# A decoder layer: the prologue with split loads, inner slots split straight from PSUM, and parts of the second and third unit projected at other places

**Profile.** One profiled execution on the slowest core, in us unless ns is written; L12 is line 12 of the kernel. 1 busy time (PEld: TensorE's weight loads), 2 busy tenths in 40 slices (PEclk: granted clock), 3 DMA queues, 4 the chain that ended last, 5 costly groups with the idle time before them and its releaser, 6 DMA issues.

```text
span 534.0 us, 10800 instructions
## 1 busy us (share of the span) xinstructions
PE 509.2 (95%) x3612; PEld 442.8 (83%) x3612; DVE 429.9 (81%) x920; ACT 307.8 (58%) x845; POOL 268.4 (50%) x216
## 2 busy tenths in 40 slices
PE   4699999999999999999999999999999969999994
PEld 4588888888888888888888888888888836879794
DVE  4878888888888888888888888888888968877585
ACT  4455756565666566656665665567556623625632
POOL 2445755484558455745574557456645625112020
PEclk9989999999999999999999999999999999999999
DMA  8093020002001100200020002000000020000001
GB/s 290 40 360 139 1 83 3 21 1 86 18 3 23 64 21 0 74 14 21 2 85 0 21 2 85 1 20 2 1 2 2 0 80 1 1 1 22 20 1 39
DMA packets 5591, 22.05 MB, mean 41 GB/s; under 512 B 545, under 2 KB 1825, under 8 KB 4002
## 3 DMA queue, kind: packets, MB, share of 16 engines
q1 hardware_dynamic: 5538, 21.38, 11.1%
HBM read 20.33 MB, written 1.05 MB: 40 GB/s over the span
## 4 chain that ended last, share of the span: by engine, by line
PE 90%; DVE 3%; issue 1%; ACT 1%; POOL 0%; POOLq 0%; DVEq 0%; ACTq 0%
PE ps L279 51%; PE ps L334 5%; PE ps L367 4%; PE ps L344 3%; PE ps L381 3%; PE ps L383 3%; PE ps L382 3%; PE ps L479 3%; PE ps L390 3%; PE ps L335 2%; PE ps L456 2%; PE ps L368 1%; PE ps L352 1%; PE ps L358 1%; PE ps L346 1%; PE ps L324 1%
## 5 line engine op out<-in xcount | busy, mean ns | idle before, releaser
L1225 POOL TENSOR_TENSOR rot<-rot,con 128x512 f32<-128x512 f32 x64 | 82.0, 1281 | 75.9 <-ACT rot L596 72.1
L596 ACT ACTIVATE rot<-ps 64x512 f32<-64x512 f32 x128 | 76.0, 594 | 47.6 <-DVE rot L857 46.1
L279 PE MATMUL ps<-xh,wh 128*128 128x256 f32 x256 | 79.2, 309 | 6.5 <-DVE wl L945 6.5
L279 PE MATMUL ps<-xl,wh 128*128 128x256 f32 x256 | 73.2, 286 | 0.0
L279 PE MATMUL ps<-xh,wl 128*128 128x256 f32 x256 | 73.2, 286 | 0.0
L1246 POOL TENSOR_TENSOR rstd<-ss,con 128x4 f32<-128x4 f32 x32 | 32.6, 1019 | 78.6 <-DVE ss L919 78.6
L647 ACT ACTIVATE sq<-ps 128x512 f32<-128x512 f32 x32 | 19.1, 598 | 76.0 <-PE ps L383 76.0
L279 PEld LDWEIGHTS ps<-xh,wh 128*128 128x128 f32 x256 | 49.6, 194 | 11.9 <-DVE xl L959 6.5
L888 DVE RECIPROCAL enzT<-cum 128x256 f32<-128x256 f32 x32 | 56.1, 1753 | 1.1
L279 PE MATMUL ps<-wh,xh 128*128 128x512 f32 x128 | 55.5, 434 | 0.2 <-POOL wl L1250 0.2
L622 ACT ACTIVATE ee<-ps,nmx 128x64 f32<-128x64 f32 x128 | 38.5, 312 | 25.6 <-DVE nmx L900 25.6
(11 more groups left out here) (151 smaller groups left out, 1502.5 us busy)
## 6 DMA issues: line engine op xcount, KB each, us to landing
wraw<-w_pairs SPq DMA_DIRECT2D x7, 1088.0 KB, 4.9
woraw<-wo_pairs SPq DMA_DIRECT2D x8, 256.0 KB, 2.6
ctxf<-ctx_feat SPq DMA_DIRECT2D x1, 2048.0 KB, 8.7
ctxt<-ctx_tok SPq DMA_DIRECT2D x1, 2048.0 KB, 13.2
acc<-x_tok SPq DMA_DIRECT2D x1, 1024.0 KB, 9.1
w1raw<-w SPq DMA_DIRECT2D x1, 1024.0 KB, 15.2
rot<-w SPq DMA_DIRECT2D x1, 1024.0 KB, 4.9
ctxf<-x_feat SPq DMA_DIRECT2D x1, 768.0 KB, 7.3
```

What stands on the lines that cost most here:

```text
L279: mm = pe.matmul(o, a, b, start=first and n == 0, stop=last and n == len(ops) - 1)
L596: return act.activation(o, i, ACT.Copy)
L1225: po.tensor_tensor(heads(dst[:, :]), heads(src[:, :]), sin2, ALU.mult).then_inc(done, 1)
```

**Old kernel.**

| what | value |
|---|---|
| median of 3 runs (lowest, highest) | 538.6 us (537.37, 539.66) |
| the profiled execution: its own time, span of its trace | 535.87 us, 534.0 us |
| busy share of the span: TensorE, VectorE, ScalarE, GpSimd | 95%, 81%, 58%, 50% |
| TensorE's share of the chain of work that ended last | 90% |
| start of the first matmul | 6.53 us |
| start of the first slot scores (unit 0) | 25.59 us |
| start of the scores of unit 1, of unit 2 | 36.49 us, 49.44 us |
| mean granted TensorE clock | 0.995 |

**Task.**

```python
q = rope(hs @ Wq.T)  ; k = rope(hs @ Wk.T)          # 16 heads of 128
v = hs @ Wv.T        ; g = hs @ Wg.T
s = clip(hs @ Ws1.T @ Ws2.T + bs2, -32, 32)         # 64 slots per head
es = exp(s)          ; enz = exp(-cumlogsumexp(s))  # = 1 / cumsum(es) along time
A = where(causal, q @ k.T * DK ** -0.5, 0)
ok = enz * (A @ es)  ; qv = softmax(ok)
W2 = where(causal, (qv * enz) @ es.T, 0)
o = W2 @ v
x = layernorm(x + (rmsnorm(o) * g * sigmoid(g)) @ Wo.T)
```

**Change tried.** The constants come in two transfers, cosine and sine ahead of the weights of v and g, and the inputs of the last three batches in two, the second batch by itself. ScalarE writes the high part of the inner slots from PSUM straight into s1, and VectorE makes the remainder from PSUM in one operation, in place of a full copy in SBUF, a cast and a subtraction. On TensorE the slots of unit 0 move between the two halves of its vg projection; the inner slots of batch 1 and the q projection of unit 1 come ahead of the scores of unit 0, and the inner slots of batches 2 and 3 move into the first step. VectorE takes the last inputs' remainder into the first step, behind the clip, and the last inner slots' remainder behind the reciprocal at its end; GpSimd's part of the remainders goes to VectorE.

```diff
-        S1_CHUNKS = ((6, slice(0, T)), (6, slice(T, 2 * T)), (7, slice(2 * T, 4 * T)))
+        S1_CHUNKS = ((6, slice(0, T)), (7, slice(T, 2 * T)), (7, slice(2 * T, 4 * T)))
...
                 sp.dma_start(raw_tiles[:, :, W_K], by_tile[:, :, W_K]).then_inc(ld_w, 16)
                 sp.dma_start(ws1_raw, ws1).then_inc(ld_ws1, 16)
+                sp.dma_start(con[:, C_COS:C_TRI], consts[:, C_COS:C_TRI]).then_inc(ld_cos, 16)
                 sp.dma_start(raw_tiles[:, :, W_VG], by_tile[:, :, W_VG]).then_inc(ld_wv0, 16)
                 sp.dma_start(wraw[:, W_S:W_END], w_pairs[0][:, W_S:W_END]).then_inc(ld_wv0, 16)
+                sp.dma_start(con[:, C_TRI:C_END], consts[:, C_TRI:C_END]).then_inc(ld_con, 16)
+                sp.dma_start(xraw[:, :, T:2 * T], x_feat[:, :, T:2 * T]).then_inc(ld_x1, 16)
+                sp.dma_start(xraw[:, :, 2 * T:B * T], x_feat[:, :, 2 * T:B * T]).then_inc(ld_xr, 16)
                 sp.dma_start(mrow[:, :, :], mask).then_inc(ld_mask, 16)
-                sp.dma_start(con[:, :], consts).then_inc(ld_con, 16)
-                sp.dma_start(xraw[:, :, T:B * T], x_feat[:, :, T:B * T]).then_inc(ld_xr, 16)
                 sp.dma_start(vec[:, :], vectors).then_inc(ld_vec, 16)
                 sp.dma_start(woraw[:, :, :], wo_pairs[0]).then_inc(ld_wo, 16)
                 sp.dma_start(acc[:, :, :], x_tok).then_inc(ld_xt, 16)
-                sp.wait_ge(x_ok, 2)
-                sp.wait_ge(s1_ok, 4)
-                sp.wait_ge(s1_last, 2)
+                sp.wait_ge(x_ok, 3)
                 sp.dma_start(ctxf[:, :, :, :], ctx_feat).then_inc(ld_tail, 16)
...
                 project_k(0)
                 pe.wait_ge(ws1_ok, 1)
                 slot_inner(0)
+                project_vg(0, 0)
+                pe.wait_ge(s1_ok, 2)
+                slots(0)
+                project_vg(0, 1)
                 pe.wait_ge(ld_con, 16)
                 pe.wait_ge(mval_ok, 1)
-                pe.matmul(ps[:, 7, 0:B], ones[0:1, :], mval[:, :], start=True, stop=True).then_inc(pe_valid, 1)
-                for tt in range(TT):
-                    project_vg(0, tt)
-                pe.wait_ge(s1_ok, 2)
-                slots(0)
+                pe.matmul(ps[:, 5, 0:B], ones[0:1, :], mval[:, :], start=True, stop=True).then_inc(pe_valid, 1)
+                pe.wait_ge(x_ok, 2)
+                slot_inner(1)
+                project_q(1)
+                pe.wait_ge(valid_ok, 1)
                 scores(0)
-                pe.wait_ge(x_ok, 2)
-                pe.wait_ge(s1_full, 1)
-                slot_inner(1)
-                pe.wait_ge(valid_ok, 1)
-                slot_inner(2)
...
                 def step(u):
                     if u > 0:
                         scores(u)
-                    project_q(u + 1)
-                    if u == 0:
-                        pe.wait_ge(s1_full, 2)
+                        project_q(u + 1)
                     slot_scores(u)
                     project_k(u + 1)
                     turn_scores(u)
                     if u == 0:
                         pe.wait_ge(s1_ok, 4)
+                    elif u == 1:
+                        pe.wait_ge(s1_ok, 6)
                     slots(u + 1)
                     if u > 0:
                         turn_outputs(u - 1)
                     project_vg(u + 1, 0)
+                    if u == 0:
+                        pe.wait_ge(x_ok, 3)
+                        pe.wait_ge(s1_ok, 4)
+                        slot_inner(2)
                     turn_probs(u)
                     project_vg(u + 1, 1)
                     token_weights(u)
                     if u > 0:
                         project_out(u - 1)
-                    if u == 0:
-                        pe.wait_ge(s1_last, 2)
                     outputs(u)
...
-                def inner_full(c):
+                def inner_high(c):
                     bank, t = S1_CHUNKS[c]
                     act.wait_ge(s1_mm, c + 1)
-                    act.activation(s1_raw[:, t], ps[:, bank, 0:t.stop - t.start], ACT.Identity,
-                                   bias=con[:, C_ONECOL:C_ONECOL + 1]).then_inc(s1_full, 1)
+                    act.activation(s1[:, t], ps[:, bank, 0:t.stop - t.start], ACT.Identity,
+                                   bias=con[:, C_ONECOL:C_ONECOL + 1]).then_inc(s1_hi, 1)
+                def high_x(t):
+                    copy(xh[:, :, t], xraw[:, :, t]).then_inc(x_hi, 1)
...
                 swap_q(0)
+                act.wait_ge(ld_con, 16)
+                inner_high(0)
                 swap_k(0)
-                act.wait_ge(ld_con, 16)
-                inner_full(0)
-                act.wait_ge(s1_full, 1)
-                copy(s1[:, 0:T], s1_raw[:, 0:T]).then_inc(s1_cp, 1)
-                act.wait_ge(ld_xr, 16)
-                copy(xh[:, :, T:B * T], xraw[:, :, T:B * T]).then_inc(x_hi, 1)
+                act.wait_ge(ld_x1, 16)
+                high_x(slice(T, 2 * T))
                 gate_tanh(0, 0)
                 values(0, 0)
                 exp_slots(0)
                 gate_tanh(0, 1)
                 values(0, 1)
+                inner_high(1)
+                act.wait_ge(ld_xr, 16)
+                high_x(slice(2 * T, B * T))
...
-                        inner_full(1)
-                        inner_full(2)
-                        act.wait_ge(s1_full, 3)
-                        copy(s1[:, T:B * T], s1_raw[:, T:B * T]).then_inc(s1_cp, 1)
-                    else:
+                    if u > 0:
...
                     exp_slots(u + 1)
+                    if u == 0:
+                        inner_high(2)
                     square_sums(u)
...
-                def low_inner(t, n, done):
-                    ve.wait_ge(s1_cp, n)
+                def low_inner(c):
+                    bank, t = S1_CHUNKS[c]
+                    ve.wait_ge(s1_hi, c + 1)
                     for q in (32, 96):
-                        ve.tensor_tensor(s1[q:q + 32, t], s1_raw[q:q + 32, t], s1[q:q + 32, t].bitcast(F32), ALU.subtract).then_inc(done, 1)
+                        ve.scalar_tensor_tensor(out=s1[q:q + 32, t], in0=ps[q:q + 32, bank, 0:t.stop - t.start], scalar=con[q:q + 32, C_ONECOL:C_ONECOL + 1],
+                                                in1=s1[q:q + 32, t].bitcast(F32), op0=ALU.add, op1=ALU.subtract).then_inc(s1_ok, 1)
...
-                ve.wait_ge(ld_mask, 16)
-                ve.tensor_reduce(mval[:, :], mrow[:, :, :], AX, ALU.max).then_inc(mval_ok, 1)
-                ve.wait_ge(ld_con, 16)
+                ve.wait_ge(ld_cos, 16)
                 times_cos(0, ps_q, qcos, pe_q, po_qr, ve_qcos)
                 times_cos(0, ps_k, kcos, pe_k, po_kr, ve_kcos)
                 low_ws2(0)
+                low_inner(0)
+                ve.wait_ge(x_hi, 1)
+                low_x(slice(T, 2 * T))
+                ve.wait_ge(ld_mask, 16)
+                ve.tensor_reduce(mval[:, :], mrow[:, :, :], AX, ALU.max).then_inc(mval_ok, 1)
+                clip(0)
+                gates(0, 0)
+                gates(0, 1)
                 ve.wait_ge(pe_valid, 1)
-                ve.tensor_scalar(valid[:, :], ps[:, 7, 0:B], 1.0, None, ALU.min).then_inc(valid_ok, 1)
-                low_inner(slice(0, T), 1, s1_ok)
-                ve.wait_ge(x_hi, 1)
-                low_x(slice(T, B * T))
-                gates(0, 0)
-                clip(0)
-                gates(0, 1)
+                ve.tensor_scalar(valid[:, :], ps[:, 5, 0:B], 1.0, None, ALU.min).then_inc(valid_ok, 1)
                 cumulate(0)
+                low_inner(1)
+                times_cos(1, ps_q, qcos, pe_q, po_qr, ve_qcos)
                 inverse_sums(0)
-                ve.wait_ge(ld_vec, 16)
-                ve.tensor_scalar(halfrb[:, :], vec[:, V_RB:V_RB + 1], 0.5, None, ALU.mult)
-                ve.tensor_scalar(gn[:, :], vec[:, V_GN:V_GN + 1], 0.5 * float(DK) ** 0.5, None, ALU.mult).then_inc(gn_ok, 1)
-                ve.wait_ge(ld_xt, 16)
-                ve.wait_ge(gn_ok, 1)
...
                     causal_scores(u)
-                    if u == 0:
-                        low_inner(slice(2 * T, B * T), 2, s1_last)
                     if b == 3 and p + 1 < PAIRS:
                         low_ws2(p + 1)
                     if u > 1:
                         accumulate(u - 2)
                     if u == LAST - 1:
                         moments_x1(0)
-                    times_cos(u + 1, ps_q, qcos, pe_q, po_qr, ve_qcos)
+                    if u > 0:
+                        times_cos(u + 1, ps_q, qcos, pe_q, po_qr, ve_qcos)
                     scaled_scores(u)
                     if u > 0:
                         gated(u - 1)
                     max_scores(u)
                     times_cos(u + 1, ps_k, kcos, pe_k, po_kr, ve_kcos)
                     clip(u + 1)
-                    if u > 0:
+                    if u == 0:
+                        ve.wait_ge(x_hi, 2)
+                        low_x(slice(2 * T, B * T))
+                    else:
...
```

(23 more changed lines are left out.)

**Effect.** Slower: a run takes 0.51% more time than it did.

The changed kernel took 540.75 us (median of 18 runs, 537.96 to 543.28), the kernel before 537.72 us beside it (18 runs): ratio 1.0051, 95% interval 1.0035 to 1.0066. The change made the kernel slower by about 2.7 us (0.0051 x 537.72). The ratio lies just past "within 0.5%", which was given 0.73, and so by itself in "slower", which was given 0.11; its interval reaches to both sides of that bound.

The account below looks back on a forecast made before the run. TensorE's order bounds the first units, then about 12.9 us of unbroken TensorE work per unit. Terms -2.8 + 2.4 + 1.25 gave about +0.9 us; predicted 539.0 us, range 536.0 to 541.2.

Parts of the forecast that it names:

- Whether the gain is kept from the first step on: After the first units, about 12.9 us of unbroken TensorE work per unit; only what is saved when the first unit ends remains.
- First term: Up to unit 0's slot scores: TensorE runs without a gap, and they start near 22.8 us instead of 25.59, 2.8 us gained.
- Second term: First step: third inner slot batch, 1.4 us of matmuls, and some 1.4 us waiting for the last inputs' low part; +2.4 us.
- Third term: Ahead of the next causal scores: VectorE's last low inner slots, 1.40 us, and a small scaling; they end near 40.0, +1.25 us.
- The clock: Before the first slot scores TensorE stands about 3 us, so the granted clock was expected to fall again.
- The rival that led to 542 us: Each of two new waits lets the clock fall once more, about 1.9 us each: 542 us; slower was given 0.11.

**Why the prediction was right on the range and wrong on one term.**

**What decided the time.** The main cause is the order of VectorE's queue. In the prologue and the first step the change puts work for later units (unit 1's low inner slots and cosine product, 1.00 + 0.69 us; the split of the last inputs, 1.22; the last low inner slots, 1.53, and two scalings) ahead of VectorE results that TensorE waits for, while VectorE stands idle for 2.86 us elsewhere. TensorE's waits for causal scores went from 2.3 us (0.8 and 0.9 in two later profiles) to 5.0. With the same instructions put into VectorE's idle time and TensorE's order, matmuls and transfers left as the change has them, the kernel took 537.21 us, ratio to before 0.9983 (0.9960 to 1.0005), where the change had 1.0051 (1.0035 to 1.0066). At the same mean granted clock, 0.992, the spans were 536.4 us before, 538.0 with the change and 535.5 with this order, so the clock makes the smaller part of the difference at most.

**Whether the gain is kept from the first step on: right.** The argument was that units then take about 12.9 us of unbroken TensorE work. The shift at the scores of unit 2, 4.2 us between the first two traces, stays within 3.9 to 4.3 us up to unit 31.

**First term, -2.8 us up to the first slot scores: the step that failed.** They were forecast near 22.8 us. They came at 25.29, and at about 24.5 in three runs with the same instructions up to there; before had 25.59 to 25.93. So the gain was 0.3 us in the first trace and about 1.2 us in those three. The sum took the durations of VectorE's queue from a trace in which less GpSimd work ran beside them, and let the queue start as early as in that trace. Both were too good. The first projections ran at the slow clock until 12.45 us (9.44 in the trace it was taken from), so the cosine product of k started at 12.26. And where GpSimd worked at the same time, VectorE's operations took longer: the low part of the second slot weights 1.36 us instead of 0.56, and the split of one batch 1.84 us where 0.9 was counted. Nor did TensorE run up to the scores without a gap, as forecast: it waited 0.75 us for the slot features and 0.71 us for the mask. VectorE and GpSimd of the changed kernel:

```profile
12.98 1.36 DVE L950 TENSOR_TENSOR ws<-wraw,ws 64x128 fp32r<-64x128 f32 x1
...
15.57 1.84 DVE L961 TENSOR_TENSOR xl<-ctxf,xh 128x512 fp32r<-128x512 f32 x1 [0.19 <-ACT xh L595]
```
```profile
15.56 1.30 POOL L1232 TENSOR_TENSOR rot<-rot,con 128x512 f32<-128x512 f32 x1
17.00 1.52 POOL L1248 TENSOR_TENSOR rot<-rot 128x512 f32<-128x512 f32 x1
```

The split starts 0.01 us behind a GpSimd operation, which ends at 16.86, and itself ends at 17.41, 0.55 us behind that; the same split with GpSimd idle took 0.69 us, at the start of the same trace. That fits an operation that stood still until the other had ended. The Trainium skill says so on its page "SBUF — State Buffer", section "Who interferes with whom": a VectorE instruction with two inputs in SBUF contends with a GpSimd instruction that reads SBUF, and the second one to start is blocked. This trace agrees, with 1.84 us against 0.69 for the split. Where the split came first, in the kernel with all of VectorE's moved work at other places, it started 0.05 us ahead of a GpSimd operation and took 0.69 us, and the GpSimd operation took 1.78 us instead of 1.29.

The move of unit 1's part alone puts a size on the order in this term: with it behind the first causal scores, the slot scores started at 22.63 us, 1.9 us earlier than in those three runs, and the kernel took 539.26 us, ratio 1.0032.

**Second term, +2.4 us in the first step: right.** The matmuls of the last inner slots and the wait for the last inputs' low part were forecast at 1.4 us each, 2.8 us together, of which the sum took 2.4. From the slot scores of unit 0 to the scores of unit 1 the three profiles of before took 10.74, 11.07 and 10.95 us and that of after 13.27, so 2.2 to 2.5 us more. The wait was 1.01 us. That VectorE sets it shows in a move of the matmuls alone behind the token weights: 540.99 us, ratio 1.0052, nothing won, since the token weights then waited 1.8 us for VectorE. With the split in VectorE's idle stretch the same way took 11.95 us.

**Third term, +1.25 us ahead of the second causal scores: right in kind, too small.** From the scores to the slot scores of unit 1 it was 2.84 us before and 4.82 after, 1.98 more. The low inner slots took 1.53 us instead of 1.40, and the scalings and the gaps between four short operations in a row the rest. Moved behind these causal scores, they left no wait there, but a new one of 0.55 us in the slots of unit 2; the kernel took 540.59 us, ratio 1.0034.

**The clock.** The forecast that it falls again behind the first wait held in this trace: 0.66 from 25 to 30 us, behind a wait of 3.13 us. But before falls too (0.66 from 25 to 30 us in its first profile, 0.71 and 0.75 from 20 to 25 us in the others), so this fall is no difference between the kernels. The rival that led to 542 us, one more fall behind each of the two new waits, did not come true in this profile: 1.00 from 36 to 43 us. Over all runs the mean clock was a little lower than before, 0.9903 against 0.9921 in 57 runs; where it fell in the runs without a profile is not known. No row gives the 1.9 us that this rival counted for a fall: the projection of k took 2.72 us in the fall (26.09 to 28.81) and 1.53 us at full clock a unit later (44.18 to 45.71).

**The sum.** -2.8 + 2.4 + 1.25 gave +0.9; as measured about -1.2 (or -0.3 in the one trace), +2.3 and +2.0, some +3. On the 538.6 us known then a sum of +0.9 gives 539.5; the 539.0 stated lies below it. The range of 536.0 to 541.2 us held the 540.75, in its upper end, by its width and not because the sum came out: two terms missed in the same direction.

**What to carry to other kernels.**

When work is pulled forward to fill one engine's waits, write down the queue of the engine that ends those waits: what counts is whether an operation for a later unit stands ahead of one that somebody waits for now, and the same work put into that engine's own idle rows can turn a loss of 0.5% into none. Take durations for such a sum from rows in which the same neighbours were at work, GpSimd beside VectorE above all. And compare two single traces only after a look at the granted clock in each: two traces of one kernel differed here by 3.0 us of span.

**What the runs showed of the hardware that was not expected.**

The stretch of slow matmuls at the start is chance to a large part: with the first matmul at 6.1 to 6.8 us in ten profiles, quick spacing (0.12 us for 256 columns instead of 0.21) began between 9.44 and 12.56 us, and in the kernel before alone at 9.44, 12.18 and 12.56. The Trainium skill has this on "TensorE: Matmul & The Clock Gate", section "What's actually happening": the number of slow matmuls at the start differs from run to run of one kernel. The traces here agree.

A cast of 128 elements on one partition (one_r) took 0.21 us in the first profile of before, where it began ahead of the next GpSimd operation, and 1.30 us in the changed kernel, where a GpSimd product ran from 32.53 to 34.51 us and was there first; it ended 0.07 us behind that product. In the second profile of before it took 1.31 us in the same way. How little an operation moves says nothing of how long it can be held.
